# Scatter matmuls on column quarters instead of column halves of TensorE

### Which function is being tuned?

```python
h = jnp.maximum(_layernorm(x, axis=-1), 0.0)
msg = relu(h[src] + edge_attr)                      # 206250 x 64
agg = jax.ops.segment_sum(msg, dst, num_segments=6250)
out = x + (relu((h + agg) @ W1 + b1) @ W2 + b2)
```

### What does the change do?

The 64 message columns of a scatter tile are loaded in two matmuls of 32 columns each, one after the other, each with the whole one-hot matrix as the moving operand. Each writes 32 PSUM partitions. Even tiles use quarters 0 and 1 of the array's columns, odd tiles quarters 2 and 3.

```diff
+QUARTER = 32
...
             for r in range(TILES_PER_CHUNK):
                 ends = r < 2 or r >= TILES_PER_CHUNK - 2
-                half = slice(r % 2 * D, r % 2 * D + D)
                 hot, cols = hots(r, ends)
-                last = nc.tensor.matmul(bank[half, cols], msg[u][:, r, :], hot, start=(r < 2),
-                                        stop=(r >= TILES_PER_CHUNK - 2))
+                for d in range(0, D, QUARTER):
+                    rows = slice(r % 2 * D + d, r % 2 * D + d + QUARTER)
+                    last = nc.tensor.matmul(bank[rows, cols], msg[u][:, r, d:d + QUARTER], hot, start=(r < 2),
+                                            stop=(r >= TILES_PER_CHUNK - 2))
             last.then_inc(signal, 1)
```

### What did one profiled run look like?

The page is one execution under the profiler, slowest core; times in us unless marked ns, Lnnn a source line. Parts: engine busy times, 40 slices in busy tenths (PEclk is TensorE's granted clock), DMA queues, the critical chain, the costliest instruction groups (busy, mean ns, idle before and its releaser), DMA issues.

```text
span 1500.9 us, 29633 instructions
## 1 busy us (share of the span) xinstructions
PE 1460.6 (97%) x10219; PEld 791.1 (53%) x10219; DVE 1050.0 (70%) x2657; ACT 144.4 (10%) x171; POOL 1130.5 (75%) x1139
## 2 busy tenths in 40 slices
PE   2999999999999999999999999999999999999997
PEld 1555555555555555555555555555555555555554
DVE  8876677667766677666766677666776667677654
ACT  5100000000000000000000000000000000001111
POOL 5777777777777777777777777777777777777774
PEclk9999999999999999999999999999999999999998
DMA  6223233232332322323223232232332323323231
GB/s 223 56 74 86 56 85 85 56 85 56 85 85 56 85 58 83 85 56 85 67 73 85 55 85 76 65 85 56 85 85 56 85 56 85 85 56 88 57 105 38
DMA packets 67163, 115.18 MB, mean 77 GB/s; under 512 B 29810, under 2 KB 32882, under 8 KB 67010
## 3 DMA queue, kind: packets, MB, share of 16 engines
q1 hardware_dynamic: 30130, 75.86, 15.4%
q0 software_dynamic: 36000, 36.94, 12.9%
q10 hardware_dynamic: 1008, 2.06, 0.4%
HBM read 111.43 MB, written 3.34 MB: 76 GB/s over the span
## 4 chain that ended last, share of the span: by engine, by line
PE 95%; DVE 2%; POOL 1%; ACT 1%; issue 1%; DMA 0%; POOLq 0%; DVEq 0%
PE ps_cand L964 86%; PE ps L383 8%; POOL gath L347 1%; ACT agg L608 1%; PE ps L421 1%; PE ps L406 1%; DVE row_sum L702 0%; DVE row_ssq L709 0%; ACT table_hi L602 0%; DVE iota_pf L666 0%; DVE xh L392 0%; DVE x_sq L431 0%; DVE xh L718 0%; PE ps L941 0%; DVE picked L781 0%
## 5 line engine op out<-in xcount | busy, mean ns | idle before, releaser
L347 POOL DMA_INDIRECT gath<-h_table,idx_pair x1125 | 1115.0, 991 | 349.1 <-issue 340.4
L964 PE MATMUL ps_cand<-table_hi,keyhot 128*128 128x448 f16 x3409 | 1204.4, 353 | 0.0
L964 PE MATMUL ps_cand<-table_lo,keyhot 128*128 128x448 f16 x3409 | 1202.7, 353 | 0.0
L781 DVE TENSOR_TENSOR picked<-ps_cand,cand_mask 128x448 f32<-128x448 f32 x487 | 302.3, 621 | 418.5 <-PE ps_cand L964 416.4
L964 PEld LDWEIGHTS ps_cand<-table_hi,keyhot 128*128 128x128 f16 x3409 | 333.8, 98 | 313.5 <-issue 5.6
L964 PEld LDWEIGHTS ps_cand<-table_lo,keyhot 128*128 128x128 f16 x3409 | 333.8, 98 | 300.2 <-issue 1.1
L789 DVE TENSOR_REDUCE gath<-picked 128x64 f32<-128x448 f32 x487 | 297.1, 610 | 0.1
L687 DVE TENSOR_SCALAR keyhot<-key_pair,key_iota 128x512 f16<-128x512 f16 (+2 forms) x868 | 259.0, 368 | 10.3 <-issue 10.1
L389 ACT ACTIVATE msg<-xh 128x832 f32<-128x832 f32 x124 | 111.3, 898 | 1326.4 <-DVE xh L813 1326.4
L813 DVE TENSOR_TENSOR xh<-gath,edge_pair 128x192 f32<-128x192 f32 (+1 forms) x485 | 178.7, 368 | 5.3 <-DMA gath<-h_table,idx_pair 5.3
L383 PEld LDWEIGHTS ps<-onehot,msg 128*64 128x64 f32 x3224 | 112.2, 139 | 46.0 <-issue 46.0
(11 more groups left out here) (57 smaller groups left out, 89.3 us busy)
## 6 DMA issues: line engine op xcount, KB each, us to landing
edge_pair<-edges_t SPq DMA_DIRECT2D x62, 832.0 KB, 4.4
gath<-h_table,idx_pair POOLq DMA_INDIRECT x1125
key_pair<-key_table SPq DMA_DIRECT2D x62, 256.0 KB
h_table<-xh SPq DMA_DIRECT2D x7, 224.0 KB, 2.1
x_b<-x_cols SPq DMA_DIRECT2D x1, 1568.0 KB
out<-x_sq SPq DMA_DIRECT2D x6, 224.0 KB, 5.5
idx_pair<-src_t SPq DMA_DIRECT2D x62, 13.0 KB, 1.7
xh<-x_rows ACTq DMA_DIRECT2D x4, 224.0 KB, 5.3
```

Source lines behind the costliest of these rows:

```text
L347: nc.gpsimd.indirect_dma_start(out=gath[u][:, r, :], out_offset=None, in_=h_table, in_offset=bass.IndirectOffsetOnAxis(ap=idx[u][:, r:r + ...
L781: nc.vector.tensor_tensor(picked[i][:, :, :], ps_cand[buf][:, 0:D * CAND].rearrange("p (d b) -> p d b", b=CAND), mask.to_broadcast([P, D, ...
L964: last = nc.tensor.matmul(bank[:, 0:D * CAND], keyhot[u % 2][:, a, i * P:(i + 1) * P], half[:, a, :, :].rearrange("p d b -> p (d b)"), sta ...
```

### How long did it take before?

| what | before |
|---|---|
| time, median of 3 runs | 1504.97 us (1502.08 to 1505.5) |
| the profiled execution | 1502.79 us, span 1500.9 us |
| PE (matmul) busy | 1460.6 us, 97% of the span |
| PEld (weight load) busy | 791.1 us, 53% |
| DVE / POOL / ACT busy | 1050.0 / 1130.5 / 144.4 us |
| chain that ended last | PE 95%: candidates (line 964) 86%, scatter (line 383) 8% |
| mean granted TensorE clock | 0.997 |

### What did the forecast say?

TensorE was taken to set the time, with 124 scatters of 1.06 us in its stream; unchanged loads plus doubled stream and any fixed record cost would add 0.35 us a chunk, 45 us, giving 1548 us (8 in 10: 1465 to 1615).

### What happened to the run time?

New time over old: 0.9892, so faster.

The changed kernel took 1488.49 us (1487.96 to 1488.93), 0.9892 of the kernel before (95% interval 0.9878 to 0.9907): it is faster by about 16.5 us. The executions of the kernel before took some 1502.5 us at a mean granted clock of 0.997 or some 1505 us at 0.991 to 0.994, and the profiled one is of the shorter sort.

What follows compares the result with a forecast made beforehand.

Steps and rivals of the forecast that it cites:

- about two of the four quarters overlap: In TensorE's scatter: both passes of a product follow each other on one quarter, so about two of four quarters overlap.
- the loads' sum: Weight loads of a chunk's scatter, 0.89 us for 26 records before, expected to come to the same sum with 52.
- The doubled stream: In each scatter the 20 or 68 one-hot columns pass twice, so columns streamed double, adding time to unchanged loads.
- A fixed cost of a record: In each scatter: if each added record cost its full 34 ns again, 0.88 us a chunk, 110 us in all.
- a nanosecond in the scatter is one on the end: In TensorE's in-order stream between gapless candidate matmuls: a nanosecond added to a scatter reaches the end, 124 times over.
- The 34 ns: Weight-load time per 64-column record in a scatter; against some 60 ns by columns, read as two halves loading side by side.
- The sentence on the other side: In the scatter: four quarters load and stream side by side, saving 0.3 us a chunk, near 1465 us; faster: chance 0.25.

### Why was the prediction wrong?

The forecast was 1548 us, some 45 us slower; the kernel took 1488.49 us, 16.5 us less than before. In what follows a record is one weight load with its matmul, and a scatter is the run of records that sums one chunk: 26 records of 64 weight columns before, 52 of 32 after.

- **The main cause: all four column quarters of TensorE work side by side, and loading the weights was what a scatter waited for.** With the records of a scatter on one, two and four quarters their loads took 2.00, 1.02 and 0.50 us, and the kernel 1650.06, 1531.85 and 1488.49 us. A record with 20 one-hot columns holds its strip of array columns for as long as its load takes, 58.3 ns for 64 weight columns and 31.7 ns for 32. Before, two strips gave two such records per 58.3 ns, 18 of them 525 ns; now four strips give four per 31.7 ns, 36 of them 285 ns. That is 0.24 us a chunk, and 0.26 us was measured (1.06 to 0.80 us).
- **The step that failed** is the one from two halves to "about two of the four quarters overlap", argued from the order of the stream: two passes of one product go to the same quarter. With four records in a row on one quarter and then four on another, the two quarters still overlapped fully (1.02 us against 2.00). From there the forecast took the loads' sum as unchanged; it fell from 0.75 to 0.50 us.
- **The doubled stream** was priced as a loss. In the nine middle tiles it hides under the load, since such records follow every 31.7 ns on a quarter and every 58.3 ns on a half with the same 20 columns streamed. In the four end tiles, with 68 columns, it does set the pace, 59 ns a record at either width; but twice the records on twice the strips take the same 236 ns (8 records at 59 / 2, 16 at 59 / 4). By this sum those tiles neither gained nor lost; no run changed them without a change of width beside them.
- **A fixed cost of a record**, up to 34 ns in the forecast, was not there for the array as a whole: 26 more records made the scatter shorter. On its own strip a load of half the columns took 31.7 ns of 58.3, so by a straight line through the two about 5 ns are fixed (an estimate).
- **What was right**: a nanosecond in the scatter is one on the end as long as candidates follow, which holds in full for 114 of the 124 scatters (with all records on one quarter a scatter took 1.50 us more, and the kernel 162 us more). The 34 ns that the forecast read for each record, 30 ns without the last load's own time, did mean that two halves already overlapped: with one half alone it was 58 ns. The sentence on the other side named the mechanism, four quarters side by side and 0.3 us a chunk, but faster as a whole got a chance of one in four.
- **What neither side had**: of some 29 us won in 114 scatters, 16 us went again. The jump back at the end of TensorE's loop is covered by a scatter of 1.06 us but not by one of 0.80, and costs 0.32 us in each of 26 turns; with the loop's end moved behind candidates the kernel took 1479.12 us, 9.4 us less, while the same edit on the kernel before gave nothing (1505.04 us). At the end of the kernel VectorE's last sum of gathered rows now comes 12.1 us after the last candidate instead of 7.7, since GpSimd's last gathers moved up by 17 us and TensorE's last candidate by 22; with two gathers moved to TensorE the changed kernel took 1486.71 us. The longer code of a branch that is skipped made TensorE wait 3.2 us behind the jump; with that branch on halves again it took 1484.94 us. And the last matmuls ran at a granted clock of 1.2 GHz instead of 2.4, 1.2 us more, which no run tried to change.

### What carries over to other kernels?

Before pricing a matmul with few moving columns, find out from the spacing of its loads whether load or stream holds its strip of the array, and how many strips are in use; narrower weights on more strips help where the load does, and cost nothing where the stream does, as long as all neighbours have the same width. Keep one width throughout a run of such matmuls: with the four end tiles alone at 64 columns the whole gain was gone (1505.68 us instead of 1479.12). When the bounding engine gets shorter, look at what its old length covered: a loop's jump, another engine's last work, the code behind a skipped branch.

### What did the runs show of the hardware that was not expected?

- A change of the weights' width between the records of one scatter cost 0.13 us (two changes in a scatter, 1.07 us against 0.80) to 0.17 us (twelve changes, 2.87 us), also between columns that do not overlap.
- The Trainium skill says in TensorEngine Tiling (Array Packing), Instruction Overhead, that each matmul has some 60 cycles of overhead and that no tiling factor should be taken from a dimension that is already small. At the granted 2.4 GHz 60 cycles would be 25 ns, an estimate from this figure of the Trainium skill. Here that does not hold as a cost of each record on the whole array: the 52 records of a scatter, 36 of them with 20 moving columns, came 9.8 ns apart on average over four quarters, and 39 ns apart on one.
- Instructions that never run cost 3.2 us, through where the code behind them comes to lie. The Trainium skill describes this in Runtime: NRT & Kernel Launch, Instruction fetch mechanics: a taken branch to code outside the blocks at hand has to fetch it first. The 16 KB packet that moves at that place in the runs with the idle stretch, and in none without it, agrees.
